# Softmax maxima for four tiles at once, weighted sums eight tiles behind, eleven slots and a ring for an unused product

## The edit

- Scores of four tiles are held, and for tiles 0 to 27 the maxima are taken for four tiles at once (units 0 to 6); tiles 28 and 29 form a pair, 30 and 31 are taken alone, as before. The exponentials of four tiles are taken in a row.
- The weighted sums of a tile stand eight slots behind its masked sums instead of six, and x has 11 slots instead of 10, where the unused product of the dots, which had 42 rows of 128 values, has a ring of 12. A block of four rows of the ring is written again only after a signal that it was written.
- The steps that fold, turn and finish a group stand later by some slots; the third group is finished behind the last block of weights.

```diff
-SLOTS = 10
+SLOTS = 11
-WX_BEHIND = 6
+WX_BEHIND = 8
-LATE_PAIRS = 2
+QUAD = 2 * PAIR
+QUADS = (NPAIR - 2) // 2
+RING, BLOCK = 12, 4
-        junk_v = sb("junk_v", [P, PAIR, DOTS_LAST, D])
+        junk_v = sb("junk_v", [P, RING, D])
-        score = sb("score", [P, 2, PAIR, ROWS])
-        kept = sb("kept", [P, 2, PAIR, ROWS + 1])
+        score = sb("score", [P, GP, PAIR, ROWS])
+        kept = sb("kept", [P, 2, QUAD, ROWS + 1])
-        ex = sb("ex", [P, PAIR, ROWS])
+        ex = sb("ex", [P, QUAD, ROWS])
+        def block_written(b):
+            ends = [dots_ahead(n + 1) for n in range(NTILE)]
+            end = (b + 1) * BLOCK
+            if end in ends:
+                return dots_done, ends.index(end) + 1
+            return junk_written, sum((c + 1) * BLOCK not in ends for c in range(b + 1))
+        def unit_of(s):
+            return s // 2 if s < 2 * QUADS else s - QUADS
...
 ScalarE, slot n
-                if n % PAIR == 1 and n <= NTILE:
-                    exponential(n - 5)
-                    exponential(n - 4)
+                if n % QUAD == QUAD - 1 and n <= NTILE:
+                    for m in range(n - 7, n - 3):
+                        exponential(m)
...
 VectorE
-                V.tensor_tensor(kept[:, s % 2, tiles, 0:ROWS], score[:, k % 2, tiles, :],
+                V.tensor_tensor(kept[:, u % 2, tiles, 0:ROWS],
+                                score[:, s % GP:s % GP + p, :, :].rearrange("p s t r -> p (s t) r")[:, tiles, :],
...
                 for r in range(a, b):
-                    ins = V.scalar_tensor_tensor(out=junk_v[:, t, r, :], in0=x[:, at(s, t), r * D:(r + 1) * D],
+                    j = dots_ahead(n) + r
+                    if j % BLOCK == 0 and j >= RING:
+                        dve.wait_ge(*block_written(j // BLOCK - RING // BLOCK))
+                    ins = V.scalar_tensor_tensor(out=junk_v[:, j % RING, :], in0=x[:, at(s, t), r * D:(r + 1) * D],
...
-                if a < b == dots_of(s * PAIR + t):
-                    ins.then_inc(dots_done, 1)
+                    if r == dots_of(n) - 1:
+                        ins.then_inc(dots_done, 1)
+                    elif j % BLOCK == BLOCK - 1:
+                        ins.then_inc(junk_written, 1)
...
-                    if has(s, 1) and s - 1 >= LATE_PAIRS:
-                        user_maxima(s - 1, k - 1, i - KEPT_AT, 1 if s - 1 == LAST_PAIR else None)
+                    if has(s, 1) and s > 1 and (s % 2 == 0 or s > 2 * QUADS):
+                        user_maxima(unit_of(s - 1), i - KEPT_AT, 1 if s - 1 == LAST_PAIR else None)
                         if i == KEPT_AT + 8:
                             if not has(s, 0) and fin and k == 0:
                                 last_block()
+                                lay_out_sums(s + 1)
+                                for finish in (finish_user, finish_stats, finish_moments, finish_variance, finish_centre):
+                                    finish(g - 1)
                                 for j in range(LAST):
-                                    if j == LAST - 2:
-                                        lay_out_sums(s + 1)
                                     short_term(g - 1, j)
+                                finish_scale(g - 1)
...
 TensorE
+                else:
+                    pe.wait_ge(user_ready, g - 1)
                 nc.tensor.matmul(ps_fin[:, 0:1], wsum_blk[:, :, :].rearrange("p t u -> p (t u)"), ones[:, :],
```

More of the change, by code:

```diff
@@ L216, in slots @@
         def slots(slot, first=0):
-            for n in range(first, NTILE + WX_BEHIND + 3):
+            for n in range(first, NTILE + WX_BEHIND + 4):
                 slot(n)
@@ L231, in dots_of, with dots_ahead, unit_first, unit_tiles @@
             return DOTS_LAST if n == LAST_TILE or n in MORE_DOTS else DOTS
+        def dots_ahead(n):
+            return sum(dots_of(m) for m in range(n))
+        def block_written(b):
[6 more added lines that the diff above has]
+            return s // 2 if s < 2 * QUADS else s - QUADS
+        def unit_first(u):
+            return QUAD * u if u <= QUADS else LAST_PAIR * PAIR
+        def unit_tiles(u):
+            return QUAD if u < QUADS else PAIR
         def masked_blocks(n):
@@ L346, in build_pblk @@
                                         own[:, :].unsqueeze(1).broadcast_to([P, tiles * ROWS, TU]),
-                                        ex[:, t:t + tiles, :].rearrange("p t r -> p (t r)").unsqueeze(2).broadcast_to(
+                                        ex[:, n % QUAD:n % QUAD + tiles, :].rearrange("p t r -> p (t r)").unsqueeze(2).broadcast_to(
                                             [P, tiles * ROWS, TU]), ALU.mult).then_inc(pblk_ready, 1)
@@ L411, in slot @@
                     build_pblk(w, 1)
-                elif tile(w) and w % PAIR == 0 and w < FIRST_LONE:
+                elif tile(w) and w % PAIR == 0 and w < FIRST_LONE - PAIR:
                     build_pblk(w)
-                if i == 0 and has(g, 2, NGROUP):
+                if n == NTILE:
+                    build_pblk(FIRST_LONE - PAIR)
+                if i == 4 and has(g, 2, NGROUP) and g < NGROUP:
                     inverse_deviation(g - 2)
+                if n >= NTILE + WX_BEHIND:
+                    if n < NTILE + WX_BEHIND + 2:
+                        inverse_deviation(n - NTILE - WX_BEHIND + 2)
                 if tile(n + 2) and n % PAIR == 0:
@@ L433, in slot @@
                     gather(0)
-                if i == 6 and 0 < g < NGROUP:
-                    gather(g)
+                if i == 0 and has(g, 2, NGROUP - 1):
+                    gather(g - 1)
             def gather_context(j):
@@ L563, in slot @@
                     masked_sums(n)
-                if n < NTILE and n >= FIRST_FOLD and (n - FIRST_FOLD) % (2 * PAIR) == 0:
+                if n <= NTILE and n >= FIRST_FOLD and (n - FIRST_FOLD) % (2 * PAIR) == 0:
                     fold_half((n - FIRST_FOLD) // (2 * PAIR))
[L566 to L569, removed]
+                if i == 1 and 1 < g <= NGROUP:
+                    pe.wait_ge(half_copied, (g - 1) * HALVES)
+                    turn_half((g - 2) * HALVES)
+                    turn_half((g - 2) * HALVES + 1)
                 if n == 0:
@@ L594, in slot @@
                     sum_weights(g)
-                if i == 7 and 0 < g:
-                    make_long(g)
-                if n < len(BUSY_LEAD):
+                if i == 1 and 1 < g <= NGROUP:
+                    make_long(g - 1)
+                if n == NTILE + 10:
+                    make_long(NGROUP)
+                if n < LEAD - 1:
                     keep_busy(ps_group[:, D:2 * D], BUSY_LEAD[n])
+                elif n < len(BUSY_LEAD):
+                    pe.wait_ge(mean_copied, n)
+                    keep_busy(wx_bank(*divmod(n - WX_BEHIND, PAIR))[:, 3 * D:4 * D], BUSY_LEAD[n])
                 if n == 5:
@@ L664, in exponential @@
                 s, t = divmod(n, PAIR)
-                act.wait_ge(nmax_ready, s + 1 + (t if s == LAST_PAIR else 0))
-                if has(s, 1):
-                    act.wait_ge(pblk_ready, weighted_blocks((s - 1) * PAIR + t))
+                u = unit_of(s)
+                j = n - unit_first(u)
+                act.wait_ge(nmax_ready, u + 1 + (t if s == LAST_PAIR else 0))
+                if n >= QUAD:
+                    act.wait_ge(pblk_ready, weighted_blocks(n - QUAD))
                 if s % GP == 0 and has(s, 1) and t == 0:
@@ L724, in slot @@
                     sum_products(LAST_TILE, 0, ROWS - DOTS_LAST)
-                if n == NTILE + 3:
+                if n == NTILE + 4:
                     exponential(LAST_TILE - 1)
-                if n == NTILE + 5:
+                if n == NTILE + 7:
+                    exponential(LAST_TILE)
                     copy_half(HALVES * NGROUP - 2)
-                    exponential(LAST_TILE)
-                if tile(w) and n != NTILE + 2:
+                if tile(w):
                     copy_weighted(w)
-                if n > LEAD and n % (2 * PAIR) == 2 * PAIR - 1 and n <= NTILE:
-                    copy_half(n // (2 * PAIR) - 2)
-                if n == NTILE + 7:
+                if n > FIRST_FOLD and (n - FIRST_FOLD) % (2 * PAIR) == 1 and n <= NTILE + 1:
+                    copy_half((n - FIRST_FOLD) // (2 * PAIR))
+                if n == NTILE + 9:
                     copy_half(HALVES * NGROUP - 1)
@@ L740, in slot @@
                     sum_products(n - 3, ROWS_AHEAD, GPROD)
-                if n % PAIR == 1 and n <= NTILE:
-                    exponential(n - 5)
-                    exponential(n - 4)
+                if n % QUAD == QUAD - 1 and n <= NTILE:
+                    for m in range(n - 7, n - 3):
+                        exponential(m)
                 if tile(n):
                     copy_sums(n)
[L746 to L750, removed]
+                if SLOTS_OF_GROUP + 1 < n <= NTILE + 1 and n % SLOTS_OF_GROUP == 1:
+                    copy_att(n // SLOTS_OF_GROUP - 1)
```

(74 more changed lines are left out.)

30 lines of the change are left out of this document (14 added, 16 removed).

## The program it belongs to

```python
# hist_items 512 x 200 x 128 f32, mask and age 512 x 200; D = 128
mean_hist = (hist_items * maskf[..., None]).sum(1) / (maskf.sum(1, keepdims=True) + 1e-06)
q = mean_hist @ Wq.T
k = jnp.einsum('btd,ed->bte', hist_items, Wk)
v = jnp.einsum('btd,ed->bte', hist_items, Wv)
scores = jnp.einsum('bd,btd->bt', q, k) * scale + jnp.log(decay + 1e-12)
scores = jnp.where(hist_mask, scores, -jnp.inf)
attn = jax.nn.softmax(scores, axis=-1)
long_term = jnp.einsum('bt,btd->bd', attn, v)
# short_term: mean of each user's last 5 valid rows; g: a gate from popularity and age of them
user = g * short_term + (1.0 - g) * long_term
# then a layer norm over D, with gamma and beta
```

## Where the time went without the edit

| | |
|---|---|
| time, median of 3 | 178.1 us (176.67 to 178.75) |
| profiled execution | 178.7 us, its span 177.0 us |
| VectorE (DVE) busy | 156.6 us, 89% |
| TensorE (PE) busy | 150.5 us, 85% |
| GpSimd (POOL) busy | 138.4 us, 78% |
| ScalarE (ACT) busy | 116.5 us, 66% |
| transfers | 55.49 MB, mean 314 GB/s |

### Profiler output for the unedited kernel

One profiled execution on the slowest core, in us unless ns is written; L12 is line 12 of the kernel. 1 busy time (PEld: TensorE's weight loads), 2 busy tenths in 40 slices (PEclk: granted clock), 3 DMA queues, 4 the chain that ended last, 5 costly groups with the idle time before them and its releaser, 6 DMA issues. The chain is left out here.

```text
span 177.0 us, 8198 instructions
## 1 busy us (share of the span) xinstructions
PE 150.5 (85%) x2821; PEld 117.3 (66%) x2821; DVE 156.6 (89%) x1329; ACT 116.5 (66%) x674; POOL 138.4 (78%) x110
## 2 busy tenths in 40 slices
PE   5865678578999999999995999999996999879980
PEld 5754567456777777785874687777776788546650
DVE  4689255999999999999999699999999999999743
ACT  2020427746357888887878498897879898959320
POOL 5748382889698979799899499999999996986101
PEclk9999699999999999999999699999999999969995
DMA  4899999999999999999999789999999960020000
GB/s 91 288 415 407 284 409 405 407 401 405 420 391 392 406 422 401 417 422 425 383 385 411 244 348 367 384 417 380 406 419 415 411 238 9 14 66 0 20 2 15
DMA packets 8009, 55.49 MB, mean 314 GB/s; under 512 B 2080, under 2 KB 3360, under 8 KB 4000
## 3 DMA queue, kind: packets, MB, share of 16 engines
q1 hardware_dynamic: 7152, 53.59, 76.7%
q0 software_dynamic: 576, 1.33, 2.4%
q10 hardware_dynamic: 240, 0.05, 0.2%
HBM read 54.70 MB, written 0.26 MB: 311 GB/s over the span
## 5 line engine op out<-in xcount | busy, mean ns | idle before, releaser
L969 DVE SCALAR_TENSOR_TENSOR junk_v<-x,ps_query 128x128 f32<-128x128 f32 x568 | 125.7, 277 | 8.6 <-ACT query L660 8.5
L357 POOL TENSOR_TENSOR gprod<-x,query 128x1024 f32<-128x1024 f32 (+1 forms) x32 | 69.5, 2173 | 14.7 <-ACT query L660 13.3
L626 ACT ACTIVATE gprod<-gprod 128x128 f32<-128x128 f32 x232 | 68.6, 303 | 10.6 <-POOL gprod L357 10.4
L457 PE MATMUL ps_acc<-x,mblk 128*16 128x128 f32 x1600 | 56.5, 275 | 5.1 <-DMA x<-in_r_hist_items_dram 2.6
L465 PE MATMUL ps_acc<-x,pblk 128*32 128x256 f32 x768 | 52.9, 391 | 2.8 <-POOL pblk L345 1.7
L457 PEld LDWEIGHTS ps_acc<-x,mblk 128*16 128x16 f32 x1600 | 44.9, 97 | 9.5 <-issue 6.2
L969 DVE DVE_READ_ACCUMULATOR junk_v<-x,ps_query 128x1 f32 x568 | 45.7, 80 | 0.0
L626 ACT ACTIVATION_READ_ACCUMULATOR gprod<-gprod 128x1 f32 x232 | 45.2, 195 | 0.0
L465 PEld LDWEIGHTS ps_acc<-x,pblk 128*32 128x32 f32 x768 | 29.0, 111 | 14.1 <-issue 2.4
L345 POOL TENSOR_TENSOR pblk<-own,ex 128x800 f32<-128x800 f32 (+1 forms) x17 | 24.3, 1433 | 2.9 <-ACT ex L671 2.7
L334 POOL TENSOR_TENSOR mblk<-own,mask_f 128x800 f32<-128x800 f32 (+1 forms) x17 | 25.0, 1470 | 0.2
(11 more groups left out here) (117 smaller groups left out, 136.2 us busy)
## 6 DMA issues: line engine op xcount, KB each, us to landing
x<-in_r_hist_items_dram SPq DMA_DIRECT2D x31, 1600.0 KB, 9.4
x<-in_r_hist_items_dram SPq DMA_DIRECT2D x1, 832.0 KB, 7.7
x<-in_r_hist_items_dram SPq DMA_DIRECT2D x1, 768.0 KB, 6.1
decay_s<-in_r_hist_age_hours_dram SPq DMA_DIRECT2D x4, 100.0 KB
out_dram<-y SPq DMA_DIRECT2D x4, 64.0 KB, 4.2
mask_u<-in_r_hist_mask_dram SPq DMA_DIRECT2D x1, 100.0 KB, 6.9
wq<-in_L_rec_Wq_dram SPq DMA_DIRECT2D x1, 64.0 KB, 7.3
wk<-in_L_rec_Wk_dram SPq DMA_DIRECT2D x1, 64.0 KB, 7.3
```

The costliest lines, as they stand in the source:

```text
L357: nc.gpsimd.tensor_tensor(gprod[:, t, 0:k * D].rearrange("p (r d) -> p r d", d=D), rows(at(s, t), ROWS - k, ROWS), query[:, s % 2, t, :].u ...
L457: ins = nc.tensor.matmul(dst[c:c + TU, 0:D], blk[:, s % 2, t, m, :], x[:, at(s, t), m * D:(m + 1) * D], start=(m < CG), stop=(m >= ROWS - CG))
L626: ins = nc.scalar.activation(src, src, ACT.Copy, accum_out=score[:, s % 2, t, at_row:at_row + 1])
L969: ins = V.scalar_tensor_tensor(out=junk_v[:, t, r, :], in0=x[:, at(s, t), r * D:(r + 1) * D], scalar=1.0, in1=c_query[t], op0=ALU.mult, op ...
```

## A guess before measuring

The prediction took VectorE to set the pace in the middle, with TensorE and the transfers close behind. Its terms summed as 178.1 - 3.6 + 0.5 + 1.0 = 176.0 us, with a range of 173.3 to 178.8 us.

## Measured

New time over old: 1.0685, so slower.

| | before | after |
|---|---|---|
| time, median of 10 runs each | 177.43 us (176.33 to 179.05) | 190.02 us (188.33 to 194.18) |
| ratio to before, 95% interval | | 1.0685 (1.0632 to 1.0739) |
| profiled execution, its span | 178.7 us, 177.0 us | 191.0 us, 189.1 us |
| last tile's query copied by ScalarE | 159.5 us | 162.4 us |
| from there to the end of the span | 17.5 us | 26.7 us |

What follows compares the result with a forecast made beforehand.

Steps and rivals of the forecast that it cites:

- VectorE sets the pace in the middle, and the change shortens its stream by 3.6 us: Middle: VectorE busy 39.38 of 40 us; seven fewer sets of maxima save 4.2 us, longer rows add 0.6 us.
- The ring of 12 rows for the unused product costs nothing: VectorE's dots: the ring's added waits are on signals up to 12 dots old, and were given nothing.
- TensorE and the transfers take back only 0.5 us of it: First middle stretch, 40 to 80 us: both have only a few per cent to give, put at 0.5 us.
- Two more tiles of weighted sums behind the last masked sums, and the third group's finish, cost 1 us: Tail: two more tiles of weighted sums and the third group's later finish were together charged 1 us.
- The third group's finish behind the last block adds to the tail: Tail: finish moves behind the last block, where VectorE waits only 2.2 us; shares the 1 us charge with the weighted sums.
- The strongest way to the other side, 180.0 us,: TensorE backlog after last query, x slots free one tile later: tail and starved loads cost 5.5 us, not 1.5; slower: 0.15.

## Afterwards

### Why the prediction was wrong

The prediction said 176.0 us, and the kernel took 190.02 us, 12.6 us more than before. The loss has two main causes. The larger is what stands on TensorE behind the last query, 10.5 us more than before ahead of the weighted sums of tile 28: the weighted sums of two more tiles, the turn and the product of a group, and a wait of 3.6 us for a copy of ScalarE. With that copy moved forward the stretch from the last query to the end took 22.0 us instead of 26.7. The other is the shorter lead of the loads of x: with a twelfth slot the kernel took 185.85 us instead of 190.02.

- **VectorE sets the pace in the middle, and the change shortens its stream by 3.6 us: the stream did get shorter, with the size a little high, but only a part of it reached the last query.** The five small instructions that find the maxima of a pair of tiles moved the dots back by about 0.12 us each, those for four tiles by 0.17, 0.17, 0.13, 0.10 and 0.13 us, 0.70 us together. Seven groups of four at 0.70 us in place of 14 pairs at about 0.58 us are 3.2 us. By another count, VectorE's stretch from its 50th to its 546th dot without its waits was 2.6 to 3.1 us shorter in the eight profiles with steps for four tiles than before. This count is good to about 1 us (the kernel before with nine slots, whose work is the same, came out 0.9 us longer), and about 0.9 us of it is the third group's finish, which moved behind this stretch. With 12 slots of x instead of 11, where the loads had their lead back, the last query still came only 0.9 to 3.0 us earlier than before, in six profiles: VectorE then waited 2.4 to 4.2 us for queries in place of 1.4.

- **The ring of 12 rows for the unused product costs nothing: right.** Dots followed each other after 0.21 us, as before.

- **TensorE and the transfers take back only 0.5 us of it: this is the step that failed first.** I read the transfers as nearly full and took that for a limit a few per cent away. What counts is how far ahead they may be asked for. A slot comes free when its weighted sums are done, so a load can be asked for (slots minus distance) tiles ahead: 10 - 6 = 4 before, 11 - 8 = 3 after. In the kernel after the queue ran nearly dry once, when the slots were to be filled for the second time (130 GB/s in the slice from 52 to 57 us), and later the loads had no room to catch up. For tile 24, as an example, ScalarE copied the weighted sums whose end frees the slot at 112.56 us and the masked sums of tile 24 at 123.96 us. Between them lie 11.4 us, which a load of 9.8 us (the page's median from issue to landing) and masked sums of 1.7 us fill. Before it was 13.9 us (108.72 to 122.63). Over all tiles whose slot had been used before, the median of this time was 11.2 us after and 14.8 us before, and 14.6 us in the kernel after with 12 slots. VectorE, whose dots need the query that comes of these sums, waited 7.5 us between its 50th and 546th dot, against 1.4 us before and 2.4 us with 12 slots. So what was to take back 0.5 us took back about 6 us, the waits that were added. A twelfth slot brought 185.85 us instead of 190.02 us (ratios to the kernel before of 1.0442 and 1.0685, with intervals that lie apart) and removed the dip. The kernel before with nine slots, a lead of three and nothing else changed, does not fix the price: three of its runs took 183.6 to 183.9 us and one 179.6 us, against 179.25 us for ten slots.

- **Two more tiles of weighted sums behind the last masked sums, and the third group's finish, cost 1 us: this step failed by the most.** It cost 9.2 us in the profiles (26.7 us from the last query to the end against 17.5 us). I had counted two tiles of weighted sums as work that TensorE does beside VectorE. Behind the last query only the dots of the last tiles are left to hide it, and VectorE then stood idle for two slices of 4.7 us. Between that query and the weighted sums of tile 28 TensorE needed 13.6 us instead of 3.1 us; the stretch from the query's copy to the end grew by less than this difference, as ScalarE made that copy 1.1 us late. Of the difference 3.6 us are a pure wait: the turn of the third group's halves stands in TensorE's order ahead of the weighted sums of tile 25, and needs a copy that ScalarE does only behind the exponentials of tiles 28 and 29; this is a matter of ScalarE's order, and not of the distance by itself. The Trainium skill, TensorE: Matmul & The Clock Gate, Step-by-step: what each phase is for, says "The MATMULs themselves stay in program order"; the trace agrees, as no matmul of tile 25 started in those 3.6 us. Behind that idle time the granted clock was 0.50 for 4 us, which is 1.2 of 2.4 GHz, and tile 25 took 3.1 us; with the copy moved forward it took 1.6 us at 1.00. The Trainium skill, Advanced Engine Details and Errata, Clock Domains, says of this chip that the array's clock is gated to 1.2 GHz when idle; by that rule the clock falls behind such a wait, and the trace agrees (0.38 us of work in 4 us, then 0.50), though behind waits of 1.6 us it fell in three profiles and not in two. The rest is work: tiles 25 and 26 at about 1.6 us each, the turn and the long-term product.

- Moving ScalarE's copy ahead of those exponentials cut the tail, the stretch from the last query to the end, to 22.0 us. On a kernel with that copy, 12 slots and earlier exponentials, the tail fell by 2.7 us with the weighted sums of tiles 28 and 29 left out, and by 1.7 us without 12 idle matmuls, while the exponentials done 5 us earlier had won nothing: TensorE's queue sets this stretch. With tiles 25 and 26 left out, the two that had come to stand behind the last query, nothing was won (22.3 us), as a wait of 1.2 us and half the clock took the place of the work. So the 4.5 us that are left above the tail of before are put down to this work by the timeline, and no run has shown that they go with it.

- **The third group's finish behind the last block adds to the tail: wrong in the other direction.** From the last block to the end it was 9.6 us before and 9.5 us after. The added instructions fell into time in which VectorE waited anyway; the wait for the long-term product fell from 2.2 to 0.8 us.

- **The strongest way to the other side, 180.0 us,** named both mechanisms, the backlog behind the last query and the loads with one tile less of lead, but priced them at 5.5 us together: the order of each engine behind the last query was not walked through, and the two costs were tied into one. They are separate: with a twelfth slot alone the kernel took 185.85 us, with the copy moved alone 187.65 us, with both 182.53 us.

What stays open: why the 9-slot kernel lost nothing in one run of four, and why the clock falls in some profiles and not in others after the same wait of 1.6 us, where the tail varied by about 1.3 us with it. What makes VectorE wait more than before when the loads have their lead back is open too. No run had the longer distance without the maxima for four tiles.

### What to carry to other kernels

When a buffer is freed by a stage that trails, count its lead as slots minus the distance of that stage, in tiles, and compare the time that this lead gives with the time from issue to landing plus the first use; here one slot more did not pay for two tiles more of distance. Walk through the tail by itself: write down, for the engine with the longest queue, everything that stands behind the last work that feeds the bottleneck, and for each item what it waits for in the other engines' fixed order. A change that relieves the engine that sets the pace in the middle is worth at most that relief (about 3 us here), while what it adds behind the last query is paid at the end (9.2 us here).

### What the runs showed of the hardware

Work taken from TensorE can come back through its clock. With the weighted sums of tiles 25 and 26 left out TensorE waited 1.2 us, then ran at a granted clock of 0.53 for 3.1 us, and the stretch from the last query to the end was 22.3 us against 22.0 us with all the work in. And 12 idle matmuls, put in to hold the clock, cost their 1.5 us in full where real work stood right in front of them and behind them: without them the clock was 1.00 from 163 to 175 us, and the stretch from the last query to the end was 1.7 us shorter. Where all the weighted sums of tile 25 followed a wait of about 1.6 us behind the last query, the clock fell to 0.50 in them in three profiles and stayed at 1.00 in two; after a wait of 3.6 us it fell in both.
